# Attention and mixture-of-experts block on one core: compact expert rows read as 47 windows at any row, and accumulating return scatters onto the output

## The chip, the cores and the metric

One core of one Trainium2 chip runs the whole kernel. The metric is the device time of one execution in microseconds. A profile gives the time of each engine's instructions: PE is TensorE, DVE is VectorE, ACT is ScalarE, POOL is GpSimd and SP is SyncE, whose queue issues most of the DMAs. POOL issues the indirect DMAs.

## The reference

4096 tokens (4 x 1024) of 128 features, all float32. A layer norm, a linear attention with 16 heads (query and key normalised to length 1, no softmax) and its projection are added to x and give x1. Then comes a second layer norm, and on its result h a feed-forward part of which every token takes two ways: a shared network with 512 hidden features, and one of 16 experts with 128 hidden features, chosen by the largest router logit.

```python
x = x + attn(_layernorm(x))                       # x1
hidden = _layernorm(x)
logits = hidden @ router_w.T
top_vals, top_idx = jax.lax.top_k(logits, 1)
routed_in = hidden * sigmoid(top_vals)            # for the chosen expert, 0 for all others
gate, up = split(routed_in @ gate_up_proj[e])
routed_out = (up * silu(gate)) @ down_proj[e]
shared = silu(hidden @ shared_gate_w.T) * (hidden @ shared_up_w.T) @ shared_down_w.T
out = x + shared + routed_out
```

## The kernel before, in words

Tokens lie in 32 tiles of 128 (NT), one token to a partition, and are worked on in 8 quads of 4 tiles (NQ, Q). The kernel has five stages, written out by hand for each engine.

**Attention and norms** (the loop over STEPS) leave x1 in `xres` and h in `h_rows`, with the token's number in column 128, and h transposed in `hT`. SP issues eight writes of zeros to all 6144 rows of the DRAM tensor `x_slots` (L299) and the expert weights, `w_dn` in one DMA (L307).

**Routing** on DVE (`choose`, `count_ahead`, L815 to L823, `place`) counts the tokens of each expert and gives each token a slot. Each expert's rows start at a multiple of 128, so at most 47 tiles of slots are in use (48 are worked on, in NG = 12 groups), and each tile has one expert, whose number PE reads from `eid` into registers. POOL scatters the 32 tiles of `h_rows` to `x_slots`, one indirect DMA each (L432). Not more than two are in flight: the DMA for tile t waits until that for t-2 has landed.

**Shared network**: `shared(lo, hi)` runs quads. For each of four slices k of the hidden features PE makes gate and up (L976 to L978, six matmuls of 512 columns), ACT the silu, DVE the product, ACT and DVE split it in a high and a low part, and PE makes the down product (L1014 to L1016, three matmuls). `turn_y` (L1065) turns the result back to tokens, and `add_shared` (L848) adds it to `xres` and raises `y_free`. Quads 0 to C1-1 = 4 come before the experts, the others behind them.

**Experts**: `over_groups` sets the order of a pipeline over 12 groups of 4 tiles, the same on every engine. SP loads a group into `xg` by one DMA (L310). PE transposes (L1108), ACT and DVE split into `xgT` (L616, L885), PE makes gate and up (L976 to L978), ACT the silu (L619), DVE the product (L889), PE transposes (L1132), DVE copies (L893), PE makes the down product with the tokens on partitions (L1124), and ACT copies four tiles at once to `yg` (L623). DVE makes the row in DRAM to which each slot goes, `home` (L880, L883). POOL sends each tile of `yg` to `y_rows` (L441), 48 indirect DMAs, again two in flight.

**Final sums**: when all 48 have landed, SP loads `y_rows` in eight DMAs into `h_rows` (L329), DVE and POOL add it to `xres` (L843, L447), and SP and ACT store the eight quads (L332, L631).

## Time and profile before

| | us |
|---|---|
| median of 3 runs | 280.3 |
| lowest, highest | 277.39, 281.85 |
| the profiled execution, its own time | 281.7 |
| its span | 279.5 |
| busy PE, DVE, POOL, ACT in the span | 194.1, 164.7, 142.4, 123.9 |

The profile is of one execution, and 2.2 us of its time lie outside the span. The busy shares (69% for PE, 51% for POOL) are means over stages with different limits, so the stages are read one by one: a table of busy time by window gives which engine is full, the order of the instructions on POOL gives the pace of the indirect DMAs, and the chain of waits gives what released what. "x1" and "x4" are counts of instructions put together in a row; in a row of the timeline the first number is the start in the span and the second the duration.

### The profile page before, as it was taken

What the parts mean: (1) busy time and instruction counts of PE and PEld (TensorE: products, weight loads), DVE (VectorE), ACT (ScalarE), POOL (GpSimd) and SP (SyncE); (2) the same over time, 40 slices, a digit from 0 to 9 for tenths busy, and PEclk for the clock granted to TensorE, in tenths of its full rate; (3) what the DMA queues carried; (4) which work ended last, traced back from release to release, by engine and by line L of the source; (5) the groups of instructions that cost most, each with busy time, mean ns of one, the idle gap of its engine ahead of it and who ended that gap; (6) DMA issues with size and microseconds to landing.
All of it is one profiled execution on the core that took longest, in us unless ns stands there. A gap on an engine that the chain in (4) does not pass through costs nothing.

```text
span 279.5 us, 3485 instructions
## 1 busy us (share of the span) xinstructions
PE 194.1 (69%) x1067; PEld 157.3 (56%) x1067; DVE 164.7 (59%) x401; ACT 123.9 (44%) x238; POOL 142.4 (51%) x148
## 2 busy tenths in 40 slices
PE   1776988898687695879999002999999999810000
PEld 1436656677487583657777002799999777500000
DVE  2269799999863869976666200577774556700040
ACT  3314557586665769445455100355554464500000
POOL 8004844658665136356755651025465756767360
PEclk9996899999977975799999855899999999975555
DMA  5998020250000000011111113234321110111397
GB/s 134 278 378 292 12 77 0 81 147 1 0 4 0 0 0 0 2 39 48 38 42 46 38 47 85 76 96 142 106 85 40 47 40 39 47 48 47 109 293 227
DMA packets 27905, 22.58 MB, mean 81 GB/s; under 512 B 2400, under 2 KB 24944, under 8 KB 27888
## 3 DMA queue, kind: packets, MB, share of 16 engines
q1 hardware_dynamic: 22640, 15.85, 19.5%
q0 software_dynamic: 2560, 5.26, 5.2%
q10 hardware_dynamic: 2688, 1.25, 1.6%
q8 instruction: 9, 0.15, 0.2%
q14 instruction: 8, 0.07, 0.1%
HBM read 11.83 MB, written 10.53 MB: 80 GB/s over the span
## 4 chain that ended last, share of the span: by engine, by line
DMA 26%; issue 20%; DVE 17%; POOL 16%; PE 13%; ACT 4%; SPq 2%; POOLq 0%; DVEq 0%; ACTq 0%
DMA y_rows<-yg,home 13%; DMA x_slots<-h_rows,pos 10%; POOL y_rows L441 8%; POOL x_slots L432 4%; DVE qkv L682 3%; DVE st L647 2%; PE quad_banks L932 2%; DMA h_rows<-y_rows 2%; DVE ss L691 2%; SPq L329 1%; PE bank L943 1%; PE bank L922 1%; POOL qkv L378 1%; DVE ss L695 1%; DMA xg<-x_slots 1%
## 5 line engine op out<-in xcount | busy, mean ns | idle before, releaser
L441 POOL DMA_INDIRECT y_rows<-yg,home x48 | 47.0, 980 | 45.4 <-DMA y_rows<-yg,home 21.4
L432 POOL DMA_INDIRECT x_slots<-h_rows,pos x32 | 32.9, 1027 | 23.2 <-DMA x_slots<-h_rows,pos 9.6
L726 DVE TENSOR_TENSOR s_act<-quad_banks,sg_act 128x512 f32<-128x512 f32 x32 | 22.0, 690 | 25.4 <-ACT sg_act L534 25.3
L378 POOL TENSOR_TENSOR qkv<-qkv,rn 128x512 f32<-128x512 f32 x16 | 16.9, 1076 | 33.7 <-DVE rn L699 33.7
L534 ACT ACTIVATE sg_act<-quad_banks 128x512 f32<-128x512 f32 x32 | 19.0, 598 | 33.2 <-PE quad_banks L978 33.1
L932 PE MATMUL quad_banks<-w_c,xT 128*128 128x384 f32 x64 | 25.5, 548 | 0.9 <-ACT w_c L543 0.6
L731 DVE TENSOR_TENSOR s_spl<-s_act,s_spl 128x512 fp32r<-128x512 f32 x32 | 21.9, 683 | 1.0 <-ACT s_spl L540 0.7
L1108 PE MATMUL bank<-ident,xg 128*128 128x128 f32 x48 | 7.7, 287 | 19.1 <-DMA xg<-x_slots 19.1
L540 ACT CAST s_spl<-s_act 128x512 fp32r<-128x512 f32 x32 | 19.6, 613 | 2.3 <-DVE s_act L726 2.3
L682 DVE SCALAR_TENSOR_TENSOR qkv<-quad_banks,rs,b_qkv 128x384 f32<-128x384 f32 x32 | 17.1, 591 | 3.7 <-PE quad_banks L932 3.6
L932 PEld LDWEIGHTS quad_banks<-w_c,xT 128*128 128x128 f32 x64 | 13.0, 214 | 10.3 <-issue 2.5
L1014 PE MATMUL bank<-s_spl,sdT 128*128 128x512 f32 x32 | 15.2, 475 | 4.6 <-DVE s_spl L731 4.6
L843 DVE TENSOR_TENSOR xres<-xres,h_rows 128x512 f32<-128x512 f32 x4 | 3.5, 866 | 25.4 <-DMA h_rows<-y_rows 25.4
L391 POOL TENSOR_TENSOR hT<-hT_raw,hT 128x512 fp32r<-128x512 f32 x8 | 10.4, 1296 | 13.4 <-ACT hT L491 13.3
L616 ACT CAST xgT<-bank 128x512 fp32r<-128x512 f32 x12 | 7.0, 587 | 22.7 <-PE bank L1108 22.7
L1108 PEld LDWEIGHTS bank<-ident,xg 128*128 128x128 f32 x48 | 5.8, 147 | 19.7 <-DMA xg<-x_slots 19.6
L647 DVE BATCH_NORM_STATS2 st<-xres 128x6 f32<-128x128 f32 x64 | 13.8, 278 | 2.3 <-DMA xres<-L_attn_x 2.1
L475 ACT ACTIVATE h_rows<-xres,nm,rs 128x128 f32<-128x128 f32 x32 | 13.2, 483 | 4.2 <-DVE nm L668 4.1
L976 PE MATMUL quad_banks<-w_gu,xgT 128*128 x48 | 14.6, 303 | 0.0
L976 PE MATMUL quad_banks<-hT,sgT 128*128 128x512 f32 x32 | 13.9, 435 | 0.0
L889 DVE TENSOR_TENSOR e_act<-quad_banks,eg_act 128x512 f32<-128x512 f32 x12 | 8.3, 692 | 9.2 <-ACT eg_act L619 9.2
L978 PE MATMUL quad_banks<-w_gu,xgT 128*128 x48 | 13.6, 283 | 0.0
(156 smaller groups left out, 558.9 us busy)
## 6 DMA issues: line engine op xcount, KB each, us to landing
x_slots<-w_raw SPq DMA_DIRECT2D x8, 387.0 KB, 5.8
xg<-x_slots SPq DMA_DIRECT2D x12, 258.0 KB, 2.8
xres<-L_attn_x SPq DMA_DIRECT2D x8, 256.0 KB, 5.9
w_raw<-L_ffn_gate_up_proj SPq DMA_DIRECT2D x4, 512.0 KB, 3.6
h_rows<-y_rows SPq DMA_DIRECT2D x8, 256.0 KB, 5.0
out<-xres ACTq DMA_DIRECT2D x4, 256.0 KB, 5.0
out<-xres SPq DMA_DIRECT2D x4, 256.0 KB, 5.0
y_rows<-yg,home POOLq DMA_INDIRECT x48, 2.2
```

Of the source, the lines that this page charges most:

```text
L378: g.tensor_tensor(v, v, r, ALU.mult).then_inc(done, 1)
L432: g.indirect_dma_start(out=x_slots, out_offset=bass.IndirectOffsetOnAxis(ap=pos[:, t:t + 1], axis=0), in_=h_rows[:, t, :], in_offset=None) ...
L441: g.indirect_dma_start(out=y_rows, out_offset=bass.IndirectOffsetOnAxis(ap=home[:, n:n + 1], axis=0), in_=yg[:, n, :], in_offset=None).the ...
L534: a.activation(sg_act[:, k % 2], pair[:, 2 * (k % 2)], ACT.Silu).then_inc(s_silu, 1)
L540: a.copy(s_spl[:, k % 2, 0], s_act[:, k % 2]).then_inc(s_hi, 1)
L647: last = v.bn_stats(st[:, t, :], xres[:, t, :])
L682: last = v.scalar_tensor_tensor(out=qkv[:, c % QRING, j, :], in0=pair[:, j, 0:QKV], scalar=rs1[:, t:t + 1], in1=b_qkv[:], op0=ALU.mult, op ...
L726: v.tensor_tensor(s_act[:, k % 2], pair[:, 2 * (k % 2) + 1], sg_act[:, k % 2], ALU.mult).then_inc(s_act_rdy, 1)
L731: v.tensor_tensor(s_spl[:, k % 2, 1], s_act[:, k % 2], s_spl[:, k % 2, 0].bitcast(F32), ALU.subtract).then_inc(s_spl_rdy, 1)
L932: last = te.matmul(pair[:, j, 0:QKV], xT[:, c % 2, P * j:P * j + P], w_c[:], start=True, stop=True)
L976: te.matmul(out, lhs[:, 0], rhs[:, 0], start=True, stop=False)
L1014: te.matmul(ps_yT[:], w[:, 0], h[:, 0], start=(k == 0), stop=False)
```

## The change

Expert rows lie in `x_slots` without gaps: expert e's first row follows expert e-1's last, 4096 rows in all, with one tile of zeros behind. They are read as 47 windows of 128 rows (NW = 32 + 15) that may start at any row: an expert with n tokens has ceil(n / 128) windows, and its last window reaches into the rows of the next expert. `win_e` holds each window's expert, `win_c` its first row; SP, PE and ACT read them into registers.

- The eight writes of zeros become one of 128 rows. `w_dn` holds one copy of the down weights for each window, loaded by 47 DMAs of 64 KB at an address from a register.
- The routing's chain ahead of `place` has four operations where it had eight. Behind it stand twelve where four stood.
- All eight quads of the shared network run before the experts. SP stores each finished quad of x1 + shared to `out` as soon as it is there.
- SP loads the windows by 47 DMAs from addresses in registers, into `h_rows` as a ring of eight groups. The loads of groups 0 and 1 stand ahead of the last two stores, all others behind them.
- PE makes the down product with the features on partitions. ACT places the result of each window in `y_all`, by one copy of 128 columns at a column from a register (`place_y`). The copies of one expert's last window and the next expert's first overlap, and the later one has the right values, so each copy waits for the one before it (`eT_sb`).
- Four columns of 128 behind one another, for s = 0 to 7, are turned back to tokens by PE (`turn_back`), once LAG = 4 groups more than s have been placed, and DVE copies them to `xres` (`copy_back`).
- POOL scatters these 32 tiles onto `out`, with the addition done by the DMA (`compute_op=ALU.add`), two in flight. The row numbers come from column 128 of `x_slots`, which ACT loads with one DMA of 4096 single words (`ids`).
- `y_rows`, its eight loads, the eight final sums and the stores behind them are gone.

The diff, cut to its core:

```diff
--- before.py
+++ after.py
@@ sizes @@
+    NW = NT + E - 1
+    NG = -(-NW // Q)
+    XRING = NQ
+    LAG = E // Q
-    x_slots = nc.dram_tensor("x_slots", (SLOTS, W), F32, kind="Internal").ap()
-    y_rows = nc.dram_tensor("y_rows", (1 + T + SLOTS, D), F32, kind="Internal").ap()
+    assert D == P and F == P and QB == 2 and NG == 12 and KC == 4 and LAG == 4
+    x_slots = nc.dram_tensor("x_slots", (T + P, W), F32, kind="Internal").ap()
+    down_rows = down.rearrange("e f h -> (e f) h")
+    out_by_token = out.rearrange("b s d -> (b s) d")
...
@@ order of the expert stage @@
-        def over_groups(step, eng, filler=lambda k: None):
...
-            filler(0)
-            step(NG // 2, 1, (3, 2))
-            filler(1)
-            step(NG // 2 + 1, 0, (3,))
+        def windows(q):
+            return range(Q * q, min(Q * q + Q, NW))
+        def over_windows(turn_x, gate_up, turn_act, down, turn_back):
+            turn_x(0)
+            turn_x(1)
+            for k in range(NG + 3):
+                if k >= LAG + 3:
+                    turn_back(k - LAG - 3)
+                if k + 2 < NG:
+                    turn_x(k + 2)
+                if k < NG:
+                    gate_up(k)
+                if 0 <= k - 1 < NG:
+                    turn_act(k - 1)
+                if 0 <= k - 2 < NG:
+                    down(k - 2)
...
@@ sync @@
-            sp.wait_ge(z_done, 1)
-            rows = x_slots.rearrange("(p r) d -> p (r d)", p=P)
-            zeros = w_raw[:, 1].rearrange("p e n -> p (e n)")
-            for i in range(ZERO_LOADS):
-                sp.dma_start(rows[:, i * ZW:(i + 1) * ZW], zeros[:, 0:ZW]).then_inc(zero_st, 16)
+            sp.wait_ge(k_set, 1)
+            sp.dma_start(x_slots[T:T + P, :], zero_rows[:]).then_inc(x_pad, 16)
...
-            sp.dma_start(w_dn[:], down.rearrange("e f h -> f e h")).then_inc(ld_wd, 16)
...
+            sp.wait_ge(win_rdy, 1)
+            for q in range(NG):
+                experts = window_experts(q, mybir.EngineType.SP)
+                for j, n in enumerate(windows(q)):
+                    sp.dma_start(w_dn[:, n, :], down_rows[bass.ds(experts[j], P), :]).then_inc(ld_wd, 16)
+            def store(c):
+                sp.wait_ge(y_free, c + 2)
+                sp.dma_start(out_rows[:, Q * c:Q * c + Q, :], xres[:, Q * c:Q * c + Q, :]).then_inc(out_st, 16)
+            for c in range(NQ - 2):
+                store(c)
             for landed in scat:
                 sp.wait_ge(landed, 16 * NT // 2)
...
+            sp.wait_ge(x_pad, 16)
+            def load_windows(q):
+                cols = window_columns(q, mybir.EngineType.SP)
+                if q >= XRING:
+                    sp.wait_ge(gT_mm, q - XRING + 1)
+                for j, n in enumerate(windows(q)):
+                    sp.dma_start(h_rows[:, n % NT, :], x_slots[bass.ds(cols[j], P), :]).then_inc(xg_ld[q % XRING], 16)
+            sp.wait_ge(win_rdy, 2)
+            load_windows(0)
+            load_windows(1)
+            for c in range(NQ - 2, NQ):
+                store(c)
+            for q in range(2, NG):
+                load_windows(q)
             for landed in back:
-                sp.wait_ge(landed, 16 * SLOT_TILES // 2)
-            y_home = y_rows[1:1 + T, :].rearrange("(j p) d -> p j d", p=P)
-            for c in [c for two in zip(range(POOL_FINAL), range(POOL_FINAL, NQ)) for c in two]:
-                sp.dma_start(h_rows[:, Q * c:Q * c + Q, 0:D], y_home[:, Q * c:Q * c + Q, :]).then_inc(ld_y[c], 16)
...
+            pool.wait_ge(out_st, 16 * NQ)
+            for n in range(NT):
+                if n % Q == 0:
+                    pool.wait_ge(home_rdy, 1)
+                    pool.wait_ge(yg_rdy, n // Q + 1)
+                if n >= 2:
+                    pool.wait_ge(back[n % 2], 16 * (n // 2))
+                g.indirect_dma_start(out=out_by_token, out_offset=bass.IndirectOffsetOnAxis(ap=home[:, n:n + 1], axis=0),
+                                     in_=xres[:, n, :], in_offset=None, compute_op=ALU.add).then_inc(back[n % 2], 16)
...
@@ scalar: the old experts() and the four last stores are removed @@
+            def x_hi(g):
+                act.wait_ge(gT_mm, g + 1)
+                if g >= 2:
+                    act.wait_ge(e_gu_mm, g - 1)
+                n = len(windows(g)) * P
+                a.copy(xgT[:, g % 2, 0, 0:n], ps_gT[:, 0:n]).then_inc(gT_hi, 1)
...
+            def place_y(q):
+                cols = window_columns(q, mybir.EngineType.Activation)
+                act.wait_ge(eT_mm, q + 1)
+                for j, n in enumerate(windows(q)):
+                    if n >= 1:
+                        act.wait_ge(eT_sb, n)
+                    a.copy(y_all[:, bass.ds(cols[j], P)], ps_eT[:, P * j:P * j + P]).then_inc(eT_sb, 1)
+
+            shared(0, NQ)
+            for landed in scat:
+                act.wait_ge(landed, 16 * NT // 2)
+            act.dma_start(ids[:], x_slots[0:T, D:W].rearrange("(t p) o -> p (t o)", p=P),
+                          allow_slow_non_contiguous=True).then_inc(ld_ids, 16)
+            act.wait_ge(win_rdy, 2)
+            over_windows(x_hi, silu_experts, nothing, place_y, nothing)
...
@@ vector @@
-            link(v.tensor_scalar(tot_i[:], ps_vk[:, 32:32 + E], float(P - 1), None, ALU.add))
-            link(v.tensor_scalar(til_i[:], tot_i[:], P.bit_length() - 1, None, ALU.logical_shift_right))
-            link(v.tensor_copy(til[:], til_i[:]))
-            link(v.tensor_tensor_scan(til_end[:], ones[:, 0:E], til[:], 0.0, ALU.mult, ALU.add))
-            link(v.tensor_tensor(base[:, 0], til_end[:], til[:], ALU.subtract))
-            link(v.tensor_scalar(base[:, 0], base[:, 0], float(P), -1.0, ALU.mult, ALU.add))
+            link(v.tensor_tensor_scan(end[:], ones[:, 0:E], ps_vk[:, 32:32 + E], 0.0, ALU.mult, ALU.add))
+            link(v.scalar_tensor_tensor(out=base[:, 0], in0=end[:], scalar=-1.0, in1=ps_vk[:, 32:32 + E], op0=ALU.add,
+                                        op1=ALU.subtract))
             link(v.tensor_tensor(base[:, 0], ps_vk[:, 0:E], base[:, 0], ALU.add))
             link(v.tensor_tensor(base[:, 1], cnt_part[:, 0], base[:, 0], ALU.add))
...
-            link(v.tensor_tensor(past[:], til_end[0:1, :].unsqueeze(1).broadcast_to([1, SLOT_TILES, E]), tile_no[:],
-                                 ALU.is_le))
-            link(v.tensor_reduce(eid_f[:], past[:], AX.X, ALU.add))
-            by_group = eid_f[:].rearrange("o (g j) -> o g j", j=Q)
-            v.tensor_scalar(eid[:, 3:NG + 3, 0], by_group, float(E - 1), float(D), ALU.min, ALU.mult
-                            ).then_inc(eid_rdy, 1)
-            v.tensor_scalar(eid[:, 1:NG + 1, 1], by_group, float(E - 1), float(D), ALU.min, ALU.mult
-                            ).then_inc(eid_rdy, 1)
...
+            link(v.tensor_scalar(tot_i[:], ps_vk[0:1, 32:32 + E], float(P - 1), None, ALU.add))
+            link(v.tensor_scalar(til_i[:], tot_i[:], P.bit_length() - 1, None, ALU.logical_shift_right))
+            link(v.tensor_copy(til[:], til_i[:]))
+            link(v.tensor_tensor_scan(til_end[:], ones[0:1, 0:E], til[:], 0.0, ALU.mult, ALU.add))
+            link(v.scalar_tensor_tensor(out=pad[:], in0=til[:], scalar=float(P), in1=ps_vk[0:1, 32:32 + E], op0=ALU.mult,
+                                        op1=ALU.subtract))
+            link(v.tensor_tensor(past[:], til_end[:].unsqueeze(1).broadcast_to([1, NG * Q, E]), win_no[:], ALU.is_le))
+            link(v.tensor_reduce(past_n[:], past[:], AX.X, ALU.add))
+            v.tensor_scalar(win_e[:], past_n[:], float(E - 1), float(D), ALU.min, ALU.mult).then_inc(win_rdy, 1)
+            link(v.tensor_tensor(past[:], past[:], pad[:].unsqueeze(1).broadcast_to([1, NG * Q, E]), ALU.mult))
+            link(v.tensor_reduce(past_pad[:], past[:], AX.X, ALU.add))
+            link(v.tensor_tensor(win_col[:], win_start[:], past_pad[:], ALU.subtract))
+            v.tensor_scalar(win_c[:], win_col[:], float(T), None, ALU.min).then_inc(win_rdy, 1)
...
+            def copy_back(s):
+                if s == 0:
+                    dve.wait_ge(ld_ids, 16)
+                    v.tensor_copy(home[:], ids[:]).then_inc(home_rdy, 1)
+                    dve.wait_ge(out_st, 16 * NQ)
+                dve.wait_ge(yg_mm, s + 1)
+                v.tensor_copy(xres[:, Q * s:Q * s + Q, :], ps_yg[:].rearrange("p (j d) -> p j d", d=D)).then_inc(yg_rdy, 1)
...
@@ tensor @@
+            def turn_x(g):
+                pe.wait_ge(xg_ld[g % XRING], 16 * (len(windows(g)) + Q * (g // XRING)))
+                if g >= 1:
+                    pe.wait_ge(gT_sb, g)
+                for j, n in enumerate(windows(g)):
+                    last = te.transpose(ps_gT[:, P * j:P * j + P], h_rows[:, n % NT, 0:D], ident[:])
+                last.then_inc(gT_mm, 1)
...
+            def down_experts(q):
+                pe.wait_ge(aT_sb, q + 1)
+                if q >= 1:
+                    pe.wait_ge(eT_sb, Q * q)
+                for j, n in enumerate(windows(q)):
+                    last = te.matmul(ps_eT[:, P * j:P * j + P], w_dn[:, n, :],
+                                     e_actT[:, q % 2, P * j:P * j + P], start=True, stop=True)
+                last.then_inc(eT_mm, 1)
+            def turn_back(s):
+                pe.wait_ge(eT_sb, min(Q * (s + LAG + 1), NW))
+                if s >= 1:
+                    pe.wait_ge(yg_rdy, s)
+                for j in range(Q):
+                    at = P * (Q * s + j)
+                    last = te.transpose(ps_yg[:, P * j:P * j + P], y_all[:, at:at + P], ident[:])
+                last.then_inc(yg_mm, 1)
+            shared(0, NQ)
+            pe.wait_ge(y_free, NQ + 1)
+            pe.wait_ge(win_rdy, 2)
             pe.wait_ge(we_lo, E // EC)
-            pe.wait_ge(ld_wd, 16)
-            over_groups(experts, pe, lambda k: gate_up_shared(C1, k))
-            shared(C1, NQ)
+            pe.wait_ge(ld_wd, 16 * NW)
+            over_windows(turn_x, gate_up_experts, turn_act, down_experts, turn_back)
```

## Rows read from the trace of the kernel before

**Rows 1.** Busy time by stretch: stretch, length, PE, PEld, DVE, ACT, POOL, clock, DMA share, GB/s

```profile
123.00:151.00 28.00, 28.00 (x128) 21.86 (x127) 17.27 (x27) 15.10 (x28) 17.55 (x18) 1.00 0.13 41
151.00:172.00 21.00, 2.83 (x13) 1.95 (x11) 3.87 (x6) 2.47 (x5) 11.13 (x12) 0.69 0.16 48
172.00:213.00 41.00, 39.38 (x318) 38.05 (x319) 26.09 (x58) 19.68 (x34) 14.42 (x16) 0.95 0.35 97
245.00:262.00 17.00, 0.82 (x5) 0.42 (x4) 0.00 (x0) 0.59 (x1) 11.48 (x12) 0.58 0.12 47
262.00:279.00 17.00, 0.00 (x0) 0.00 (x0) 4.07 (x5) 0.00 (x0) 4.70 (x4) 0.50 0.85 247
```

**Rows 2.** The chain that ended last, by line, from the page

```profile
DMA y_rows<-yg,home 13%; DMA x_slots<-h_rows,pos 10%; POOL y_rows L441 8%; POOL x_slots L432 4%; DVE qkv L682 3%; DVE st L647 2%; PE quad_banks L932 2%; DMA h_rows<-y_rows 2%; DVE ss L691 2%; SPq L329 1%; PE bank L943 1%; PE bank L922 1%; POOL qkv L378 1%; DVE ss L695 1%; DMA xg<-x_slots 1%
```

**Rows 3.** The page's groups of instructions: busy, mean ns, idle before and its releaser

```profile
L441 POOL DMA_INDIRECT y_rows<-yg,home x48 | 47.0, 980 | 45.4 <-DMA y_rows<-yg,home 21.4
L432 POOL DMA_INDIRECT x_slots<-h_rows,pos x32 | 32.9, 1027 | 23.2 <-DMA x_slots<-h_rows,pos 9.6
```

**Rows 4.** Timeline of POOL: first and last scatters, and two between

```profile
116.78 1.50 POOL L432 DMA_INDIRECT x_slots<-h_rows,pos  x1 [4.19 <-DVE pos L800]
...
167.67 0.96 POOL L432 DMA_INDIRECT x_slots<-h_rows,pos  x1 [0.79 <-DMA x_slots<-h_rows,pos]
186.62 0.96 POOL L441 DMA_INDIRECT y_rows<-yg,home  x1 [17.99 <-ACT yg L623]
...
204.05 0.96 POOL L441 DMA_INDIRECT y_rows<-yg,home  x1 [0.30 <-DMA y_rows<-yg,home]
...
245.26 0.96 POOL L441 DMA_INDIRECT y_rows<-yg,home  x1 [1.08 <-issue]
...
260.08 0.96 POOL L441 DMA_INDIRECT y_rows<-yg,home  x1 [0.30 <-DMA y_rows<-yg,home]
```

**Rows 5.** DMA issues of the page: KB each, median us from issue to landing

```profile
xg<-x_slots SPq DMA_DIRECT2D x12, 258.0 KB, 2.8
...
y_rows<-yg,home POOLq DMA_INDIRECT x48, 2.2
```

**Rows 6.** Timeline of PE: quads turned back, and the first expert group

```profile
141.45 0.60 PE L1065 MATMUL bank<-ident,yT 128*128 128x128 f32 x4
...
150.44 0.60 PE L1065 MATMUL bank<-ident,yT 128*128 128x128 f32 x4
...
172.95 1.12 PE L1108 MATMUL bank<-ident,xg 128*128 128x128 f32 x4 [19.12 <-DMA xg<-x_slots]
...
238.71 0.60 PE L1065 MATMUL bank<-ident,yT 128*128 128x128 f32 x4
...
245.84 0.66 PE L1065 MATMUL bank<-ident,yT 128*128 128x128 f32 x4 [0.68 <-ACT yT L590]
```

**Rows 7.** Timeline of DVE: the routing's chain

```profile
112.15 0.17 DVE L815 TENSOR_SCALAR tot_i<-bank 128x16 int32<-128x16 f32 x1
...
117.78 0.94 DVE L829 TENSOR_TENSOR past<-til_end,tile_no 1x768 f32<-1x768 f32 x1
118.75 0.94 DVE L831 TENSOR_REDUCE eid_f<-past 1x48 f32<-1x768 f32 x1
119.73 0.17 DVE L833 TENSOR_SCALAR eid<-eid_f 1x48 int32<-1x48 f32 x1
```

**Rows 8.** Timeline of SP's queue: the loads behind the last scatter

```profile
262.36 5.42 SPq L329 DMA_DIRECT2D h_rows<-y_rows  x8
```

**Rows 9.** Timeline of PE: the first gate matmul of two expert groups in turn

```profile
189.07 0.37 PE L976 MATMUL quad_banks<-w_gu,xgT 128*128 x1
...
192.28 0.37 PE L976 MATMUL quad_banks<-w_gu,xgT 128*128 x1
```

**Rows 10.** Copies out of PSUM, by line: durations in ns, first and last start

```profile
L515 ACT COPY wb<-bank x4: 239/243/248, 35.5 to 86.7; 128x128 f32<-128x128 f32 x4
```

**Rows 11.** The page's group of the addition of a quad from PSUM, as Rows 3

```profile
L848 DVE TENSOR_TENSOR xres<-bank,xres 128x512 f32<-128x512 f32 x8 | 5.5, 682 | 2.4 <-PE bank L1065 2.4
```

More of the change, by code:

```diff
@@ L255, in slots, with window_experts, window_columns @@
             return dram[bass.ds(g * (Q * P), Q * P), :].rearrange("(j p) d -> p j d", p=P)
+        def window_experts(q, engine):
+            _, vals = nc.values_load_multi_w_load_instructions(
+                win_e[0:1, Q * q:Q * q + Q], engines=(engine,), min_val=0, max_val=(E - 1) * D,
+                skip_runtime_bounds_check_because="VectorE made them as D * min(a count of experts, E - 1)")
+            return vals
+        def window_columns(q, engine):
+            _, vals = nc.values_load_multi_w_load_instructions(
+                win_c[0:1, Q * q:Q * q + Q], engines=(engine,), min_val=0, max_val=T,
+                skip_runtime_bounds_check_because="VectorE made them as min(the window's first slot, T)")
+            return vals
         def gate_up_banks(par):
             return pair[:, 2 * par:2 * par + 2, :].rearrange("p a (b n) -> p (a b) n", b=2)
-        def over_groups(step, eng, filler=lambda k: None):
-            step(0, 1, (1, 0))
-            step(1, 0, (2, 1, 0))
-            step(1, 1, (3, 2, 1, 0))
-            step(2, 0)
-            step(2, 1)
-            for i in range(3, NG // 2):
-                step(i, 0)
-                step(i, 1)
-            step(NG // 2, 0, (3, 2, 1))
-            filler(0)
-            step(NG // 2, 1, (3, 2))
-            filler(1)
-            step(NG // 2 + 1, 0, (3,))
+        def windows(q):
[14 more added lines that the diff above has]
+                    down(k - 2)
         @block.sync
@@ L306, in _ @@
                 sp.dma_start(w_raw[:, n % 2], gate_up[e].rearrange("e h f -> h e f")).then_inc(ld_we[n], 16)
-            sp.dma_start(w_dn[:], down.rearrange("e f h -> f e h")).then_inc(ld_wd, 16)
-            def load_group(g, par):
-                sp.dma_start(xg[:, par], slots(x_slots, g)).then_inc(xg_ld[par], 16)
-            def experts(i, par, stages=(3, 2, 1, 0)):
-                g = i * 2 + par
-                if 0 in stages:
-                    if not (isinstance(i, int) and g < 2):
-                        sp.wait_ge(gT_mm, g - 1)
-                        sp.wait_ge(home_rdy, g - 1)
-                    load_group(g, par)
+            sp.wait_ge(win_rdy, 1)
@@ L626, in _ @@
-            shared(0, C1)
-            over_groups(experts, act, lambda k: silu_shared(C1, k))
-            shared(C1, NQ)
-            for c in range(POOL_FINAL, NQ):
-                act.wait_ge(fin, c - POOL_FINAL + 1)
-                act.dma_start(out_rows[:, Q * c:Q * c + Q, :], xres[:, Q * c:Q * c + Q, :]).then_inc(out_st, 16)
+            def x_hi(g):
[4 more added lines that the diff above has]
+                a.copy(xgT[:, g % 2, 0, 0:n], ps_gT[:, 0:n]).then_inc(gT_hi, 1)
@@ L895, in _, with x_lo @@
-            shared(0, C1)
-            over_groups(experts, dve, lambda k: act_shared(C1, k))
-            shared(C1, NQ)
-            add_experts(NQ - 1)
+                add_shared(hi - 1)
+            def x_lo(g):
+                n = len(windows(g)) * P
+                dve.wait_ge(gT_hi, g + 1)
+                if g >= 2:
+                    dve.wait_ge(e_gu_mm, g - 1)
+                v.tensor_tensor(xgT[:, g % 2, 1, 0:n], ps_gT[:, 0:n], xgT[:, g % 2, 0, 0:n].bitcast(F32), ALU.subtract
+                                ).then_inc(gT_sb, 1)
@@ L1087, in shared @@
                 turn_y(hi - 1)
-            def columns(g, which):
-                _, vals = nc.values_load_multi_w_load_instructions(
-                    eid_flat[0:1, bass.ds((g * 2 + which) * Q, Q)], engines=(mybir.EngineType.PE,), min_val=0,
-                    max_val=(E - 1) * D,
-                    skip_runtime_bounds_check_because="VectorE made them as D * min(a count of experts, E - 1)")
-                return vals
-            eid_flat = eid[:].rearrange("o g s j -> o (g s j)")
-            gu_cols = w_gu[:].rearrange("p s e c -> p s (e c)")
```

232 lines of the change are left out of this document (83 added, 149 removed).

## The prediction

> **What bounds the kernel now.** I read the table of busy time by stretch first [rows 1]. From 123 to 151 PE is full, with the shared network. From 151 to 172 it is nearly idle, from 172 to 213 it is nearly full again, with the experts, and in the last 34 us it does almost nothing. The chain of waits tells what holds it up in the idle stretches: the two kinds of indirect DMA. The return scatters and their landings are 21% of the span, those to `x_slots` 14% [rows 2]. One scatter is 0.98 us of work on POOL, 47.0 for the 48, yet POOL idles 21.4 us more for their landings [rows 3], since only two may be in flight and one needs 2.2 us from issue to landing [rows 5].
>
> So the end is set thus: the last x scatter starts at 167.67 [rows 4], the first expert group is there at 172.95 after 19.12 us of waiting [rows 6], the first return scatter starts at 186.62, the 48th at 260.08 [rows 4], the loads of `y_rows` are issued from 262.36 [rows 8], and sums and stores fill the rest, to 279.5.
>
> The pace of the return scatters is the number to read with care. Over all 48 it is (260.08 - 186.62) / 47 = 1.56 us. From the eleventh (204.05) on, when no window load runs beside them, it is 56.03 / 37 = 1.51. In the last twelve, when PE too is quiet, it is 14.82 / 11 = 1.35 [rows 4]. In the new kernel most of them run beside a working PE and few loads: 1.48, between the last two.
>
> **The change, part by part.**
>
> *Attention stage.* Eight writes of zeros go. The span ends in a chain that has no early DMA of more than 1% in it [rows 2], so I count 0; the bound is a gain of 1 us.
>
> *Routing chain.* Ahead of `place` four small DVE links of about 0.21 us go, a gain of 0.84. Behind it the row of four operations becomes twelve: four small links return (0.84), `pad`, `win_col` and `win_c` come (0.6), and a second product and a second reduction over 768 elements, 0.94 each [rows 7], less one small operation: +3.2. PE waits for DVE there, so the shared network is 3.2 - 0.8 = 2.4 later, and since PE is full behind it [rows 1], nothing takes it back.
>
> *Shared network without a break.* A quad takes 150.44 - 141.45 = 9.0 us. The turn of quad 3 is at 150.44; that of quad 6 would be 27.0 later, at 177.4, plus 2.4 = 179.8. From there to the turn of quad 7 it was 245.84 - 238.71 = 7.1, with its last addition 0.66 + 0.68 behind [rows 6, 11]. So the last `y_free` rises at 179.8 + 7.1 + 1.3 = 188.3. The x scatters, over at 170, are hidden under it with 18 us to spare. That also covers their slowing by the 47 loads of `w_dn` and by the stores that now run beside them, up to 0.5 us each. What filled 151 to 172 with nothing now holds the quads that came last before.
>
> *First expert group.* SP issues the last store only at 188.3 and has windows 8 to 11 behind it; PE turns group 2 before gate and up of group 0. Five issues at 5.42 / 8 = 0.68 [rows 8] and 2.8 to landing [rows 5] give 194.5. No row shows an issue with an address from a register. Below, it costs no more than 0.68; above, I allow 1.4, twice that. At 0.68 four windows take 2.7 us, less than a group takes on PE, and the ring lets SP run ahead.
>
> *Expert steps.* A group takes 192.28 - 189.07 = 3.2 us on PE [rows 9]. ACT's four copies in `place_y` are 0.24 each [rows 10], which with the wait for one another I take at 0.35, 1.4 together for the one copy of before; ACT stays under 3.2. So steps 0 to 6 last 7 x 3.2 = 22.4, less 1.5 for the stages that the first two lack: 215.4. `turn_back(0)` then waits until group 4 is placed (about 1.7), turns (0.5), and DVE copies 0.7. POOL starts at 218.3, say 219 with PE's lower clock at the start, as after the idle time of before [rows 1]. Every later step has the same wait: 3.2 + 0.5 + 1.7 = 5.4, against four scatters at 1.48 = 5.9. POOL and its DMAs set the pace even if the addition costs nothing. The load of 4096 single words has 30 us until `home` is needed; in its place it costs 0, at most 1 through the loads beside it.
>
> *Return scatters.* 32 for 48, but each now adds to what stands in DRAM. No row shows an accumulating DMA. Let a landing be later by d. With two in flight the pace grows by d / 2, and the span is 219 + 31 x (1.48 + d / 2) + 2.2 + d + 0.6 = 267.7 + 16.5 d, where 0.6 is what lies behind the last landing. The lower bound is d = 0, the old row is read while the new one arrives. The upper one is a whole load ahead of the write: 2.8 less 0.4 of issue, d = 2.4, which gives 307. The nearest row is the scatter itself: of its 2.2 us POOL's work is 0.98 [rows 3, 5], and the other 1.2 hold a read in SBUF and a write in DRAM. The new form needs a read in DRAM ahead of that write, and the rows go through the engines twice. I take d = 1.1, nearly that part once more: 267.7 + 18.2 = 285.9.
>
> The Trainium skill has a rule that speaks against the change: "Collectives: The Full Stack", in its section on the bandwidth ceiling and the fold count, says that a DMA addition needs two source reads and so two read descriptors for each piece, which halves the rate. By it all of the 1.2 us doubles, and the sum would be 267.7 + 16.5 x 1.24 = 288.2, where mine is 285.9. No run here shows it yet.
>
> *The tail.* From the last scatter's landing to the end it was 279.5 - 262.3 = 17.2 us of loads, sums and stores; now it is 0.6. The stores are paid in the shared stage, on SP and DMA engines that were idle there.
>
> **Sum.** The span goes from 279.5 to 285.9, +6.4. The experts' scatters start 32.4 later than at 186.62, 16 fewer give back 25.0 at 1.56, the tail gives 16.6, the better pace of the rest about 2.5, and the addition takes 18.2. With 2.2 outside the span the profiled time is 288.1 for 281.7. The profiled execution was 0.5% above the median, so against 280.3 I predict 287.
>
> **Rivals.**
>
> *A, the forecast, chance 0.40:* d of 1.05 or more. Spans 285 to 300, times 286 to 301 on the median's scale.
>
> *B, the addition is free or nearly so, d below 0.4, chance 0.24.* This one ends on the other side. For it: most of the 2.2 us may be the confirmation of the write, which stays one. The span is 267.7 to 274, the time 268 to 275. It decides from d = 0.4 down: above that the gain is under 2%. The Trainium skill's page "DMA: Bandwidth & Descriptors", in its anatomy of one DMA, puts a fixed cost of about 2.0 us mostly to the write receipt; the 2.2 from issue to landing agrees with its size, and by that rule one more read is small and B holds.
>
> *C, the addition costs about half of that part, d of 0.4 to 1.05, chance 0.22.* The span is 274 to 285, the time 275 to 286, within 2%. At d = 0.6, half of 1.2, it is 277.6 and 279.
>
> *D, the issue side is the new bound, chance 0.14.* 47 window loads with addresses from registers on SP at 1.4 make 5.6 a group, or ACT's register reads and chained copies make more than 3.2. At 5.0 a step the start moves by 7 x 1.8 = 12.6 to 231.6. With d = 0 the span is 280.3, about no change; with d = 0.6 it is 290.2, slower.
>
> **How the numbers follow.** About 2% is what a measurement of this kernel can tell from no change, that is a time under 274.7 or over 285.9. Slower: A 0.37, D 0.07, together 0.44. Same: C 0.20, A 0.03, B 0.02, D 0.07, 0.32. Faster: B 0.22, C 0.02, 0.24. The range 269 to 303 leaves out the low edge of B, for which both d and the start would have to be at their best, and d above 2. A alone has 283 to 301.
>
> **What would show it.** In the changed kernel's profile the return scatters' median from issue to landing is the first thing to read: 3.3 for A, 2.2 for B. The distance of their starts on POOL should be 2.0 for A, and their idle time should be put down to their own landings. The first should start near 219, with gate and up of the first expert group near 195. PE's gap from 151 to 172 should be gone, with the shared network until 188. If the first scatter starts after 225, step by step over 4 us, it is D, and the row of the window loads on SP's queue, or ACT's, tells which. The prediction is wrong if the landing is under 2.6 or if scatters wait for DVE's copies and not for their DMAs.

## The result, and the profile after

| | before | after |
|---|---|---|
| median, us | 280.93 (10 runs) | 296.86 (10 runs) |
| lowest, highest | 277.39, 283.92 | 294.18, 301.88 |
| profiled execution, its span | 281.7, 279.5 | 299.5, 297.5 |

The changed kernel is slower: the ratio is 1.0629, with a 95% interval of 1.0574 to 1.0684. Here and below a ratio leaves out the executions of either kernel in which the chip was in its slower state, so it is not the ratio of the medians. The forecast was 287, or +2.4%; the sign was right, the size less than half, and the span was 11.6 us longer than the 285.9 of the sum. The profiled execution of the changed kernel is 2.6 us above the median, so some of the 11.6 belongs to that one execution.

The first thing to read was the return scatters. From the page of the changed kernel, its groups of instructions and its DMA issues:

```profile
L458 POOL DMA_INDIRECT out<-xres,home x32 | 49.9, 1559 | 66.2 <-DVE xres L915 55.0
L448 POOL DMA_INDIRECT x_slots<-h_rows,pos x32 | 33.4, 1044 | 26.2 <-DMA x_slots<-h_rows,pos 17.1
...
h_rows<-x_slots SPq DMA_DIRECT2D x47, 64.5 KB, 1.9
...
out<-xres,home POOLq DMA_INDIRECT x32, 3.3
```

The landing is 3.3 us, as theory A wanted. But POOL is not idle for it: one accumulating scatter is 1559 ns of POOL's own work, where a plain one was 980 [rows 3]. The timeline of POOL for them, first, fourth to sixth and last:

```profile
230.35 1.61 POOL L458 DMA_INDIRECT out<-xres,home  x1 [54.45 <-DVE xres L915]
...
236.03 1.55 POOL L458 DMA_INDIRECT out<-xres,home  x1 [0.30 <-issue]
238.24 1.56 POOL L458 DMA_INDIRECT out<-xres,home  x1 [0.65 <-issue]
240.10 1.56 POOL L458 DMA_INDIRECT out<-xres,home  x1 [0.30 <-issue]
...
290.44 1.55 POOL L458 DMA_INDIRECT out<-xres,home  x1 [0.30 <-issue]
```

The pace is (290.44 - 230.35) / 31 = 1.94 us, and the gap is the bare 0.30 between two instructions in 24 of 31 cases, not a wait for a landing. The other seven are the first scatters of a quad, with 0.60 to 0.70 (238.24 above is one). The first starts at 230.35, not at 219, and from the last start to the end of the span pass 7.1 us, not 3.9.

The timeline of PE, from quad 0 of the shared network to the first two columns turned back, shows where the start went:

```profile
127.29 0.63 PE L1037 MATMUL bank<-s_spl,sdT 128*128 128x512 f32 x1 [4.87 <-DVE s_spl L754]
...
131.04 0.60 PE L1088 MATMUL bank<-ident,yT 128*128 128x128 f32 x4
...
193.60 0.66 PE L1117 MATMUL bank<-ident,h_rows 128*128 128x128 f32 x4 [0.78 <-DVE xres L865]
195.80 1.08 PE L1117 MATMUL bank<-ident,h_rows 128*128 128x128 f32 x4 [1.55 <-DVE xgT L891]
198.38 1.09 PE L1117 MATMUL bank<-ident,h_rows 128*128 128x128 f32 x4 [1.49 <-DVE xgT L891]
199.12 0.56 PE L999 MATMUL quad_banks<-w_gu,xgT 128*128 x1
...
211.21 0.63 PE L1117 MATMUL bank<-ident,h_rows 128*128 128x128 f32 x4 [0.22 <-DVE xgT L891]
...
215.09 0.63 PE L1117 MATMUL bank<-ident,h_rows 128*128 128x128 f32 x4 [0.22 <-DVE xgT L891]
...
228.09 0.66 PE L1153 MATMUL bank<-ident,y_all 128*128 128x128 f32 x4 [1.56 <-ACT y_all L643]
...
233.56 0.66 PE L1153 MATMUL bank<-ident,y_all 128*128 128x128 f32 x4 [1.55 <-ACT y_all L643]
```

An expert step is 215.09 - 211.21 = 3.9 us, not 3.2 [rows 9], and each of the turns up to there waits for DVE's `xgT`. In steps with a `turn_back` PE waits 1.56 for ACT's copies and a step is 5.5, as forecast (5.4).

### The profile page after: what moved, and what is told of

It is laid out like the page before. It is cut to its first block, busy times and chain, and to the rows that moved or that the text cites. A ratio compares the mean times of both kernels' runs of the same rounds, so it can differ in the third digit from the quotient of the medians.

```text
span 297.5 us, 3871 instructions
## 1 busy us (share of the span) xinstructions
PE 206.2 (69%) x1092; PEld 162.6 (55%) x1092; DVE 165.9 (56%) x386; ACT 127.5 (43%) x273; POOL 140.5 (47%) x128
## 3 DMA queue, kind: packets, MB, share of 16 engines
q0 software_dynamic: 5632, 4.21, 10.2%
HBM read 11.71 MB, written 6.37 MB: 61 GB/s over the span
## 4 chain that ended last, share of the span: by engine, by line
PE 40%; POOL 17%; DVE 17%; issue 15%; ACT 8%; POOLq 1%; ACTq 0%; DVEq 0%
POOL out L458 12%; PE quad_banks L999 6%; PE quad_banks L1000 6%; PE quad_banks L1001 6%; PE bank L1037 3%; PE bank L1117 3%; POOL qkv L395 2%; PE quad_banks L955 2%; PE bank L1038 2%; PE bank L1039 2%; DVE xgT L891 2%; ACT xgT L627 2%; DVE ss L714 2%; ACT y_all L643 1%; DVE st L670 1%
## 5 line engine op out<-in xcount | busy, mean ns | idle before, releaser
L458 POOL DMA_INDIRECT out<-xres,home x32 | 49.9, 1559 | 66.2 <-DVE xres L915 55.0
L955 PE MATMUL quad_banks<-w_c,xT 128*128 128x384 f32 x64 | 30.5, 635 | 1.2 <-ACT xT L495 0.6
L891 DVE TENSOR_TENSOR xgT<-bank,xgT 128x512 fp32r<-128x512 f32 (+1 forms) x12 | 8.2, 680 | 25.6 <-ACT xgT L627 25.6
L955 PEld LDWEIGHTS quad_banks<-w_c,xT 128*128 128x128 f32 x64 | 15.0, 245 | 12.5 <-issue 6.0
L627 ACT CAST xgT<-bank 128x512 fp32r<-128x512 f32 (+1 forms) x12 | 6.9, 576 | 26.5 <-PE quad_banks L1001 22.3
L643 ACT COPY y_all<-bank 128x128 f32 x47 | 12.5, 266 | 11.6 <-PE bank L1143 7.5
L999 PE MATMUL quad_banks<-w_gu,xgT 128*128 x47 | 15.0, 319 | 0.1
L670 DVE BATCH_NORM_STATS2 st<-xres 128x6 f32<-128x128 f32 x64 | 13.8, 278 | 1.9 <-DMA xres<-L_attn_x 1.6
L1001 PE MATMUL quad_banks<-w_gu,xgT 128*128 x47 | 13.8, 293 | 0.0
L1000 PE MATMUL quad_banks<-w_gu,xgT 128*128 x47 | 13.8, 293 | 0.0
L1153 PE MATMUL bank<-ident,y_all 128*128 128x128 f32 x32 | 5.2, 286 | 12.1 <-ACT y_all L643 12.1
```

The lines of the kernel that those rows point to most:

```text
L458: g.indirect_dma_start(out=out_by_token, out_offset=bass.IndirectOffsetOnAxis(ap=home[:, n:n + 1], axis=0), in_=xres[:, n, :], in_offset=N ...
L955: last = te.matmul(pair[:, j, 0:QKV], xT[:, c % 2, P * j:P * j + P], w_c[:], start=True, stop=True)
L999: te.matmul(out, lhs[:, 0], rhs[:, 0], start=True, stop=False)
L1000: te.matmul(out, lhs[:, 0], rhs[:, 1], start=False, stop=False)
L1001: return te.matmul(out, lhs[:, 1], rhs[:, 0], start=False, stop=True)
```

## The experiments

Each run was timed beside the kernel before, whose medians lie between 280.98 and 282.28, and a ratio is to those runs on the same chip. The changed kernel has 1.0629.

### The addition left out

```diff
-   in_=xres[:, n, :], in_offset=None, compute_op=ALU.add)
+   in_=xres[:, n, :], in_offset=None)
```

> The changed kernel with its 32 return scatters as plain writes. The addition is left out: the rows overwrite x1 + shared. Theory P (the addition makes each scatter 1.56 us of POOL's work where a plain one has 0.96, and that sets the pace): POOL 0.96 each, starts 1.4 to 1.5 apart instead of 1.94, landing 2.2, the span 31 x 0.45 + 1.1 = 15 us shorter than the changed kernel's, 280 to 284. Rival L (the later landing sets the pace): also about 15 us shorter, but through the landing; the next run tells the two apart. Rival S alone (only the late start costs): no change beyond 3 us. The first scatter stays near 230 under all of them.

Measured: 283.11 us, ratio 1.0082 (0.9994 to 1.017), span 278.5. The timeline of POOL, first, second and last:

```profile
228.08 0.96 POOL L458 DMA_INDIRECT out<-xres,home  x1 [53.79 <-DVE xres L915]
229.34 0.95 POOL L458 DMA_INDIRECT out<-xres,home  x1 [0.30 <-issue]
...
272.01 0.96 POOL L458 DMA_INDIRECT out<-xres,home  x1 [0.30 <-DMA out<-xres,home]
```

The pace is 43.93 / 31 = 1.42 and the landing 2.2. Within a quad of four the starts are 1.26 apart, POOL's 0.96 and 0.30, and the first of a quad is about 0.5 later. So the addition costs 0.52 us at each of 31 steps, 16.2 us, and 0.6 behind the last start (6.5 for 7.1). The medians differ by 13.8. The first scatter is still at 228. The addition is almost the whole distance to the kernel before: without it, and with x1 and the shared result lost, the rest of the change comes out level, or up to 1.7% behind.

### Four in flight instead of two

```diff
-   home_rdy, back = sem("home_rdy"), [sem("back0"), sem("back1")]
+   home_rdy, back = sem("home_rdy"), [sem(f"back{i}") for i in range(4)]
...
-   if n >= 2:
-       pool.wait_ge(back[n % 2], 16 * (n // 2))
+   if n >= 4:
+       pool.wait_ge(back[n % 4], 16 * (n // 4))
```

> The changed kernel with four accumulating scatters in flight instead of two. Theory P (POOL's own work of 1.56 + 0.3 sets the pace): pace 1.94 and time unchanged within 1%. Rival L (landing 3.3 with two in flight sets it): pace down towards 1.65 or less, 9 us or more shorter.

Measured: 297.98 us, ratio 1.0615 (1.0472 to 1.0757), the same as the changed kernel. The first and the last scatter on POOL:

```profile
232.82 1.61 POOL L458 DMA_INDIRECT out<-xres,home  x1 [56.64 <-DVE xres L915]
...
290.62 1.55 POOL L458 DMA_INDIRECT out<-xres,home  x1 [0.30 <-issue]
```

The pace is 57.80 / 31 = 1.86, which is 1.56 + 0.30. POOL's own work sets it, and the landing does not. The 0.3 more at the first scatter of each quad is gone here, and it is the whole of 1.94 - 1.86; the time doesn't show it, since the first scatter starts 2.5 us later in this trace. My account of the pace falls here, though its number (2.03) was near.

### Half of the rows

```diff
-   ...IndirectOffsetOnAxis(ap=home[:, n:n + 1], axis=0), in_=xres[:, n, :], ...
+   ...IndirectOffsetOnAxis(ap=home[0:64, n:n + 1], axis=0), in_=xres[0:64, n, :], ...
```

> The changed kernel where each return scatter sends only rows 0 to 63 of its tile; the other half of the rows is left out. If POOL's work for an accumulating scatter goes by the rows (a descriptor for each), it falls from 1.56 towards 1.0 or below, and the pace from 1.94 to about 1.4 or to what PE's steps of 5.4 us a quad allow. If it is a fixed cost of the instruction, it stays at 1.56 and the pace at 1.94.

Measured, in a single run: 296.37 us. POOL's work for one is this row of the scatter's tile (ns, lowest, median, highest):

```profile
L458 POOL DMA_INDIRECT out<-xres,home x32: 1399/1402/1471, 231.3 to 287.6; - x32
```

64 rows fewer take 1.557 - 1.402 = 0.155 us off, 2.4 ns a row. If that holds down to no rows, which two points can't show, about 1.25 us is there whatever the rows (an estimate); a plain one with all 128 rows is 0.96 in total. So the rival that it goes by rows is wrong for most of the cost. The software queue's packets, from the pages of the changed kernel, of the run without the addition and of this one, do go by rows: 5632, 2048 and 3584. Less 1024 for the x scatters, that is 144, 32 and 80 a scatter: 64 rows fewer make 64 packets fewer. Why the addition costs POOL 0.6 us more stays open.

### Windows turned one group ahead

```diff
     turn_x(0)
-    turn_x(1)
     for k in range(NG + 3):
...
-        if k + 2 < NG:
-            turn_x(k + 2)
+        if k + 1 < NG:
+            turn_x(k + 1)
```

> The changed kernel with the windows turned one group ahead of gate and up instead of two, as the old kernel did. Theory S (with two groups ahead and two buffers of xgT, the split of group k+2 waits for gate and up of group k, and the turn of the next group for that split, so a step is a chain of 3.87 us where PE has 3.2 us of work): steps 0 to 6 fall to 3.2 to 3.4, the first scatter starts 4 to 5 us earlier, the time is 4 to 6 us shorter. Rival A (ACT's copies to y_all or PE's register reads make the step 3.87): steps stay at 3.87, time unchanged.

Measured: 289.46 us, ratio 1.0336 (1.0166 to 1.0507), and in its trace, from the timeline of PE, the first turn, the first gate matmul and two later turns:

```profile
189.97 0.66 PE L1116 MATMUL bank<-ident,h_rows 128*128 128x128 f32 x4 [0.79 <-DVE xres L864]
...
192.91 0.56 PE L998 MATMUL quad_banks<-w_gu,xgT 128*128 x1
...
204.54 0.60 PE L1116 MATMUL bank<-ident,h_rows 128*128 128x128 f32 x4
207.86 0.60 PE L1116 MATMUL bank<-ident,h_rows 128*128 128x128 f32 x4
```

A step is 3.3 us, PE no longer waits for `xgT`, and from the first group's turn (189.97) to the first scatter (218.63) pass 28.7 us where the changed kernel has 230.35 - 193.60 = 36.8. It is 8.1 in the trace and 7.4 in the medians, more than the 4 to 6 expected. Of the 8.1, 2.6 stand ahead of the first gate matmul (192.91 - 189.97 = 2.9, where the changed kernel has 199.12 - 193.60 = 5.5), since it no longer waits for the turn of group 2; the other 5.5 are in the steps behind it. Theory S holds. The cause can be read in the diff: `xgT` has two buffers, so `x_hi(k + 2)` waits for `gate_up(k)`; behind it come `x_lo`, the turn of group k+3, and only then `gate_up(k + 1)`. This chain, 1.5 + 0.6 + 0.7 + 0.6 and the hand-overs between, is the 3.9. Turning further ahead made the engines take turns.

### The DVE chain spread over two quads

The twelve operations (`win`) stand in six pieces in quads 2 and 3 instead of in one.

```diff
     for c in range(lo + 1, hi):
         act_shared(c, 0)
         lo_shared(c - 1, KC - 1)
+        if c == 3: win(3)
         act_shared(c, 1)
         lo_shared(c, 0)
+        if 1 < c < 4: win((0, 4)[c - 2])
         act_shared(c, 2)
         lo_shared(c, 1)
+        if 1 < c < 4: win((1, 5)[c - 2])
         add_shared(c - 1)
         act_shared(c, 3)
         lo_shared(c, 2)
+        if c == 2: win(2)
```

> The changed kernel with the twelve DVE operations that make win_e and win_c spread over quads 2 and 3 of the shared network, one or a few in each slot, instead of 5.4 us in one piece in quad 0. Theory G (in one piece they idle PE for 5.3 us, and PE's clock then falls to 1.2 GHz for some 4 us, 4.9 us later in all than in the kernel before): quad 3 is turned back 4 to 5 us earlier relative to the first x scatter, and the time is 4 to 5 us shorter, 292 to 293. Rival C (what delays the shared network is the traffic of the 47 loads and the stores beside it): no change.

Measured: 289.82 us, ratio 1.0313 (1.0225 to 1.0401), 7.0 below the changed kernel, which is more than expected. In its trace, timeline of PE:

```profile
124.38 0.60 PE L1104 MATMUL bank<-ident,yT 128*128 128x128 f32 x4
133.39 0.60 PE L1104 MATMUL bank<-ident,yT 128*128 128x128 f32 x4
```

Quad 0 is turned 124.38 - 119.23 = 5.2 us behind the first x scatter, where it was 131.04 - 119.49 = 11.6, and 123.45 - 116.78 = 6.7 in the kernel before. PE's granted clock up to there (119.0 to 124.4) is 0.95, where it was 0.55 behind the gap. So theory G holds, and putting the chain elsewhere even gains 1.5 over before. The 47 loads are still there, but they start at 140.22 where they started at 124.48, so this run alone doesn't exclude rival C. The changed kernel's own trace does: from quad 0 to quad 6, with the loads and stores beside them, it takes (185.04 - 131.04) / 6 = 9.0 us a quad, as the kernel before does without them.

### Both at once

Windows one group ahead and the spread chain, together.

> The changed kernel with both schedule faults mended at once: windows turned one group ahead, and the DVE chain spread over quads 2 and 3. The accumulating scatters stay, two in flight. Nothing is left out. If the two gains (7 us and 7 us against the changed kernel) are separate terms ahead of the first return scatter, they add up: first scatter near 213, time 282 to 285, within 2% of the kernel before. If they overlap, because something else (the last stores, the x scatters) then holds the experts up, the time stays at 287 or more.

Measured: 285.14 us (279.82 to 286.63, 4 runs) beside 281.58 for the kernel before. The runs lie too far apart for a ratio; the kernel before has 278.58 to 283.86 in 7. The first scatter in its trace starts at 215.04, the last at 275.42. The start came 2 us later than the expected 213, about where the sum of both gains puts it, and the median just above the expected 282 to 285. With both mended the change is near the kernel before, by the medians 1.3% behind it; which of the two is faster is not shown.

### The order of the shared quads, alone

The kernel before with `C1 = 7` for `C1 = 5`.

> The kernel before with seven quads of the shared network ahead of the experts instead of five. This prices the change of order alone. If the gap of PE of 19 us from 153 to 172 holds two quads of 9 us, the first return scatter starts within 2 us of 186.6, the end stays with the 48 scatters, and the time is unchanged within 1%. If work in the gap slows the x scatters or comes late, the scatters start 3 us or more later and the time rises by that.

Measured: 279.79 us, ratio 0.997 (0.9798 to 1.0142). The first return scatter starts at 184.50. So PE's gap [rows 1] holds two quads at no cost that this interval could tell. The third quad doesn't fit, which the next two runs price.

### Plain scatters and a sum behind them, with seven or eight quads first

`C1` is 7 in the first run and 8 in the second. `copy_back` writes to `h_rows`, POOL scatters without the addition to `y_rows`, and the loads, sums and stores of the kernel before follow. Windows are turned one group ahead.

```diff
-   shared(0, NQ)
+   shared(0, C1)
    over_windows(...)
+   shared(C1, NQ)
```

> The changed kernel's windows and columns, one group ahead, but seven shared quads ahead of the experts and the eighth behind them; 32 plain scatters into y_rows, then loads, sums and stores as in the kernel before. Nothing is left out. By theory P plus S: experts from 174, first scatter at about 203, pace 1.42, last one at 247, its landing 2.2, then the old tail of 17: a span of 266 to 269, 11 to 13 us (4% or more) below the kernel before. Rival: the shared quad behind the experts and the old tail's waits push it to 275 or more, or the pace of the scatters is that of PE's steps (5.4 us a quad, 1.35 each), which would not show.

> As the run with seven quads first, but all eight quads ahead of the experts. Against it this costs the part of the eighth quad that the x scatters do not hide. By the sum: the first scatter at about 217, as in the run with one group ahead, and a span 10 to 14 us longer than with seven first. If the order does not matter, the two have the same time within 1%.

Measured: with seven 279.19 us, ratio 0.9993 (0.9901 to 1.0085), first scatter 213.36, last 258.56; with eight 284.92, ratio 1.0211 (0.9939 to 1.0482), first scatter 223.29. The forecast of 4% below the kernel before was wrong: the first scatter came 10 us late. From PE's timeline of the run with seven, the turn of quad 6 and the first turn of a window:

```profile
183.71 0.66 PE L1109 MATMUL bank<-ident,yT 128*128 128x128 f32 x4 [0.68 <-ACT yT L608]
185.15 0.66 PE L1138 MATMUL bank<-ident,h_rows 128*128 128x128 f32 x4 [0.79 <-DVE xres L878]
```

All of the lateness lies ahead of the experts: they start at 185.15 where 174 was forecast, and the 28.2 us from there to the first scatter are the 29 that were forecast. The kernel before with seven quads first starts them at 172.16, 13.0 earlier. Of this the chain on DVE, still in one piece, explains 6.1: quad 6 is turned 183.71 - 118.81 = 64.9 behind the first x scatter, there 174.90 - 116.10 = 58.8. The rest is a first x scatter that is itself 2.7 later in this trace, and 4.2 for PE, which turns the first window only behind the last shared quad.

Of the 28.2 us the kernel before needs 186.62 - 172.95 = 13.7 [rows 4, 6]. The 14.5 between are the four groups of LAG and PE's wait for ACT's copies, the price of windows that may start at any row. The pace, 45.20 / 31 = 1.46, and the tail, 277.5 - 258.6 = 18.9, came as expected. The eighth quad ahead costs about 10 at the first scatter and 6 in the medians; the pace behind it is 42.67 / 31 = 1.38 and gives 2.5 back.

### Four in flight where the scatters are plain

The kernel before, with four semaphores for each kind of scatter instead of two; and the kernel of the last section with six quads first, the DVE chain spread, and the same.

> The kernel before with four indirect DMAs in flight instead of two, for both kinds of scatter. A plain scatter is 0.96 us on POOL and 2.2 to 2.7 to landing, so with two in flight the landing sets the pace (1.64 and 1.56); with four POOL's 1.26 does. Expected: x scatters 32 x 0.35 = 11 us shorter, the first expert group at 160 to 162, return scatters 48 x 0.28 = 13 us shorter, 20 us or more off the span: 256 to 262. Rival: the DMA engines or POOL's descriptor ring serve no more than two at a time; then pace and time stay within 1%.

> The kernel with windows, plain scatters and final sums (as the run with seven quads first), but six quads first, the DVE chain spread, and four indirect DMAs in flight for both kinds. Nothing is left out. By the terms found so far: x scatters over at 162 to 164, experts from 165, first return scatter 28 us later at 193, 32 x 1.35 = 43 (PE's steps of 5.4 us a quad), tail 19: a span near 255. Against the kernel before with four in flight it should be level or a few us shorter: 16 scatters of 1.27 fewer (20 us) against 14 us more from first group to first scatter.

Measured: the kernel before with four in flight 260.93 us, ratio 0.929 (0.9202 to 0.9378); the other 263.46, ratio 0.9395 (0.9322 to 0.9469). From the first one's trace, POOL:

```profile
118.86 1.50 POOL L432 DMA_INDIRECT x_slots<-h_rows,pos  x1 [3.33 <-DVE pos L800]
...
159.19 0.96 POOL L432 DMA_INDIRECT x_slots<-h_rows,pos  x1 [0.30 <-issue]
178.23 0.95 POOL L441 DMA_INDIRECT y_rows<-yg,home  x1 [18.09 <-ACT yg L623]
...
238.64 0.96 POOL L441 DMA_INDIRECT y_rows<-yg,home  x1 [0.30 <-issue]
```

The pace is 40.33 / 31 = 1.30 for the x scatters and 60.41 / 47 = 1.29 for the return scatters, against 1.64 and 1.56 [rows 4]. Ten lines changed make a kernel that is 7% faster than the one before and 12% faster than the changed one. The version with windows is 2.5 us behind it: it has 16 scatters fewer (20.6 us at 1.29) and reaches its first at 201.57, 23.3 later. Its own forecast, a first scatter at 193 and a span near 255, was missed: the span is 261.4. From its timelines of SP's queue and of PE:

```profile
138.82 29.58 SPq L326 DMA_DIRECT2D w_dn<-L_ffn_down_proj  x47
169.13 28.84 SPq L337 DMA_DIRECT2D h_rows<-x_slots  x47
172.57 1.08 PE L1154 MATMUL bank<-ident,h_rows 128*128 128x128 f32 x4 [5.31 <-DMA h_rows<-x_slots]
```

The last x scatter starts at 158.35 and lands 2.5 us later, but SP is busy with the 47 loads of `w_dn` until 168.4, because spreading the DVE chain lets them start 14 us later than in the changed kernel (138.82 for 124.48). PE idles 5.31 us for the first window. Without that the version with windows would be level with the other or a little ahead, as an estimate from this one wait; it was not run. So the comparison of the two doesn't show that windows must lose.

## Why the prediction was right or wrong

The span was to be 285.9 and was 297.5. The 11.6 us fall into these terms:

- *Up to the first x scatter*, +3.5 (119.49, where the sum had 116.78 - 0.84). It can't be put down to the change. Five profiles of kernels whose instructions are the same up to there have it at 115.36, 115.81, 119.43, 119.49 and 120.44, and three profiles of the kernel before and its variants have it from 116.10 to 118.86. PE's granted clock was 0.99 to 1.00 through the first 80 us in the two early ones; in the three late ones it fell, to 0.78 from 40 to 60 in that of the changed kernel. That the clock is the cause was not tested. Taking one profile's start as the start was a source of error of 4 us that the prediction didn't name.
- *The routing chain*, 4.1 where 2.4 stood, +1.7. The count of operations and their durations were right: they run from 120.52 to 125.96, 5.4 us where it was 2.1. What was left out is what PE does after the gap: behind 4.87 us of idle time its matmuls of 512 columns run at 0.43 us each, not 0.23, from 127.29 to the turn at 131.04. The granted clock there is 0.55, so nearly all of it is at 1.2 GHz. Moving the chain gave more than this term, 7 us. I had seen that PE waits there for DVE and priced the wait, yet took the place of the chain as given.
- *From the last `y_free` to the first return scatter*, 36.8 where 30.7 stood, +6.1. This is the step that failed. "ACT stays under 3.2. So steps 0 to 6 last 7 x 3.2 = 22.4, less 1.5 for the stages that the first two lack" compared sums of busy time by engine. It didn't follow one buffer: two groups ahead with two buffers of `xgT` make a chain through three engines of 3.9. Seven steps of 3.87 are 27.1, which is 4.7 of the 6.1. Nor did the first step come out shorter, for which 1.5 had been taken off: gate and up of group 0 ran from 199.1 to 202.0 at a granted clock of 0.50 (1.2 GHz), behind PE's waits for the first splits. The run with one group ahead showed the cause: there the whole stretch is 28.7. The part on SP was right: an issue with an address from a register, register work included, took 28.43 / 47 = 0.60 us for `w_dn` and 5.48 / 8 = 0.69 for the first eight window loads, which landed after 1.9 us. ACT's four copies took 1.39 for the 1.4 forecast. So neither cause of rival D was there, though its first sign (a first scatter behind 225) and its start of 231.6 came true; its other sign, steps over 4 us, did not.
- *The pace*, -2.9: 1.94 where 2.03 stood. The number was near, the mechanism wrong. The growth of the landing, d = 1.1, was measured as 3.3 - 2.2 = 1.1. But 0.6 of it is POOL's own work (1.56 for 0.96) and only 0.5 is the DMA's part (1.74 for 1.24). With two in flight the landing allows (3.3 + 0.3) / 2 = 1.80; POOL allows 1.86. The forecast that idle time would be put down to the scatters' landings was wrong: "issue" stands there. The Trainium skill, "Collectives: The Full Stack", in the bandwidth ceiling and the fold count, has an addition in the DMA need two source reads. The packets grew, 144 for 32, but the bytes on the software queue did not (4.21 MB with and without the addition), nor did the bytes read from HBM (11.71 MB), and the DMA's part grew by 0.5, not by the whole 1.24. The Trainium skill, "DMA: Bandwidth & Descriptors", in the anatomy of one DMA, has most of the fixed time in the write receipt; a growth of 0.5 does not speak against that, and no run separates the receipt.
- *Behind the last start*, 7.1 where 3.9 stood, +3.2. The 3.9 were the landing, 3.3, and 0.6 behind it, for which no row stood. The landing ends at 293.7, and 3.8 us more pass to the end of the span. The trace shows what they hold, the drain with which each engine's sequencer closes the program. POOL's and SP's in the changed kernel, and POOL's in the kernel before:

```profile
L66 POOLq DRAIN  x1: 7222/7222/7222, 290.1 to 290.1; - x1
L66 SPq DRAIN  x1: 7/7/7, 293.9 to 293.9; - x1
...
L68 POOLq DRAIN  x1: 7838/7838/7838, 271.4 to 271.4; - x1
```

SP, which waits for the landings, is through at 293.9. POOL's drain ends at 290.1 + 7.2 = 297.3, and that is 5.3 behind the end of POOL's last scatter (290.44 + 1.55). It is 5.3 as well in the runs with four in flight, half of the rows, without the addition and one group ahead. In the kernel before it ends at 279.3, 6.6 behind POOL's last sum, and sets the end too, a little behind the last store. So this term is POOL's work and 5.5, the landing is not in it, and that is why the addition costs 0.6 here and not 1.1. What the drain waits for no run shows.

Right were the sign, the cost of the addition in size (16.2 + 0.6 where 18.2 stood); the shared stage filling PE's gap; the step of 5.4; and rival B's decision point. In the two spans the first scatter starts 43.7 later, the 16 scatters fewer and the other pace give 13.4 back and the shorter tail 12.3, which makes +18.0. By the same split the sum had 32.4 for the start and 15.5 for the tail, so the late start and the drain are what made +2.4% into +6.3%. B was not the case, but the run without the addition shows what it would have given: level, not 4% faster, because the start was 9 us late and the stretch behind the last start 3.7 longer.

## What to carry to other kernels

Ask of a chain of small DMAs first whether the issuing engine or the landing sets its pace: the gap before each issue tells it, and where it is the landing, more of them in flight cost four semaphores and gave 7% here. Before moving work ahead by one more stage, follow each buffer with fewer copies than stages through the engines; sums of busy time by engine don't show such a chain. When a piece is moved, look at what its result releases: spreading the DVE chain brought PE 7 us and held SP's loads up later. And a serial piece on one engine costs the others twice, here 3.2 us more of wait and 1.7 at the lower clock after it, so it belongs where that engine has slack.

## What the runs showed of the hardware

- An accumulating indirect DMA of 128 rows of 512 bytes took 1.56 us of POOL's time and landed 3.3 us after its start (medians); the plain one 0.96 and 2.2. With 64 rows it was 1.40. It made 144 packets, with 64 rows 80, the plain one 32.
- Four plain indirect DMAs in flight kept a pace of 1.29 to 1.30 us in the kernel before, POOL's 0.96 and 0.30 between instructions, and 1.32 to 1.35 in the version with windows; two in flight gave 1.38 to 1.87. Of accumulating ones, four in flight gave 1.86 and two 1.94.
- POOL's drain at the end of the program ended 5.3 us after its last indirect DMA instruction did. Where that came last (seven traces, with the addition or without), the span ended 3.7 to 4.3 us after the landing.
- On SP a DMA of 64 KB with its address from a register took 0.33 us of issue and 0.60 with the register work around it; a static one of 256 KB took 0.40 to 0.51 of issue.
- Behind 4.87 us of idle time PE ran 3.8 us at a granted clock of 0.55, with 0.43 us for a matmul of 512 columns; at 1.00 it is 0.23.
